# Node tables, input and result laid out by lane, the middle layer's node features kept in SBUF, and loads of 125 rows sent as 112 and 13

**Profile.** One profiled execution on the slowest core, in us unless ns is written; L12 is line 12 of the kernel. 1 busy time (PEld: TensorE's weight loads), 2 busy tenths in 40 slices (PEclk: granted clock), 3 DMA queues, 4 the chain that ended last, 5 costly groups with the idle time before them and its releaser, 6 DMA issues.

```text
span 3670.8 us, 116264 instructions
## 1 busy us (share of the span) xinstructions
PE 3195.4 (87%) x39555; PEld 2981.3 (81%) x39555; DVE 2326.9 (63%) x5347; ACT 1633.9 (45%) x2155; POOL 2031.5 (55%) x2300
## 2 busy tenths in 40 slices
PE   0238999999999999788888978999999889999995
PEld 0227988888888888677777868999999879999995
DVE  7569998888888888688888563333333333333334
ACT  0132678788999999678888641000000310000000
POOL 7651234455666666434434236666666666766763
PEclk9869999999999999899999889999999999999997
DMA  2561345555666666577777439999999799999996
GB/s 92 102 64 43 154 192 227 196 227 225 236 250 247 238 255 234 206 215 238 234 233 235 147 87 323 402 403 402 402 402 402 267 326 402 402 402 402 402 402 226
DMA packets 321231, 967.64 MB, mean 264 GB/s; under 512 B 145402, under 2 KB 238594, under 8 KB 262238
## 3 DMA queue, kind: packets, MB, share of 16 engines
q1 hardware_dynamic: 274386, 893.02, 65.6%
q0 software_dynamic: 46784, 73.84, 6.9%
HBM read 700.07 MB, written 269.81 MB: 264 GB/s over the span
## 4 chain that ended last, share of the span: by engine, by line
PE 63%; DVE 14%; issue 9%; POOL 5%; DVEq 5%; DMA 3%; ACT 1%; POOLq 0%; SPq 0%; ACTq 0%
PE ps L1079 47%; PE ps L1102 11%; DVE union L781 5%; PE ps L1071 3%; DVE union L894 3%; DVE abuf L905 3%; POOL abuf L1189 2%; DVEq L905 1%; DVEq L444 1%; PE ps L1158 1%; POOL union L1189 1%; POOL acc L1177 0%; DMA msg<-y_tab,idx 0%; DMA abuf<-x_pad 0%; DVEq L903 0%
## 5 line engine op out<-in xcount | busy, mean ns | idle before, releaser
L1242 POOL DMA_INDIRECT msg<-y_tab,idx x1368 | 1540.9, 1126 | 1034.7 <-ACT idx L1359 657.0
L1079 PE MATMUL ps<-union,abuf 128*128 128x192 bf16 x14896 | 1265.3, 247 | 13.3 <-DVEq L758 10.2
L1079 PEld LDWEIGHTS ps<-union,abuf 128*128 128x128 f16 x14896 | 1229.9, 98 | 17.5 <-issue 10.6
L1380 ACT ACTIVATE abuf<-ps 128x784 f16<-128x784 f32 x1216 | 1001.1, 823 | 238.7 <-PE ps L1102 210.8
L781 DVE TENSOR_TENSOR union<-lane,union 128x1568 f16<-128x1568 f16 (+3 forms) x1440 | 949.8, 710 | 31.3 <-PE ps L1102 27.9
L1079 PE MATMUL ps<-early,abuf 128*128 128x195 bf16 x7546 | 853.4, 249 | 0.0
L1079 PEld LDWEIGHTS ps<-early,abuf 128*128 128x128 f16 x7546 | 677.1, 99 | 100.9
L1102 PE MATMUL ps<-union 128*128 128x392 f16 (+2 forms) x4288 | 689.8, 288 | 51.2 <-DVE union L781 50.0
L1359 ACT ACTIVATE idx<-src_g 128x6 int32 (+1 forms) x228 | 46.4, 204 | 1282.5 <-PE ps L1071 1281.1
L1149 PE MATMUL ps<-union 128*64 128x128 f32 x7280 | 448.8, 278 | 72.1 <-ACT union L1398 72.0
L1149 PEld LDWEIGHTS ps<-union 128*64 128x64 f32 x7280 | 395.1, 137 | 125.7 <-DVE abuf L905 110.5
(11 more groups left out here) (230 smaller groups left out, 1292.7 us busy)
## 6 DMA issues: line engine op xcount, KB each, us to landing
abuf<-a_dram SPq DMA_DIRECT2D x304, 1568.0 KB
a_dram<-abuf SPq DMA_DIRECT2D x76, 3136.0 KB
union<-in_edge_attr_dram SPq DMA_DIRECT2D x728, 160.0 KB, 2.8
msg<-y_tab,idx POOLq DMA_INDIRECT x1368
y_tab<-union SPq DMA_DIRECT2D x28, 336.0 KB, 2.9
y_tab<-early SPq DMA_DIRECT2D x7, 682.5 KB, 15.9
abuf<-x_pad SPq DMA_DIRECT2D x7, 448.0 KB, 6.2
abuf<-x_pad SPq DMA_DIRECT2D x14, 224.0 KB, 2.7
```

The costliest lines, as they stand in the source:

```text
L1079: last = nc.tensor.matmul(ps[:, bank, 0:3 * width_of[r]], abuf[:, buffer, hi * P:(hi + 1) * P], ycols[r][:, hi, :], start=hi == 0, stop=hi ...
L1242: pool.indirect_dma_start(msg[:, s, 0:3 * width_of[r]], None, y_tab[r], bass.IndirectOffsetOnAxis(ap=idx[:, s:s + 1], axis=0)).then_inc(ga ...
L1380: A.activation(abuf[:, j, :].rearrange("p (h w d) -> p w h d", w=WPB, d=WD) [:, w:w + 2, :, :], ps[:, w % 4:w % 4 + 2, 0:WIN].rearrange("p ...
```

**Old kernel.**

- median of 3 runs: 3671.97 us (3650.14 to 3688.0)
- the profiled execution: 3672.57 us, span on the core 3670.8 us
- granted TensorE clock, mean: 0.965
- busy share: PE / DVE / POOL / ACT: 87% / 63% / 55% / 45%
- the chain that ended last, by engine: PE 63%, DVE 14%, issue 9%, POOL 5%, DMA 3%
- DMA while rounds 1 and 2 load matrices: 402 GB/s in most slices
- DMA over the span: 264 GB/s

**Reference program.**

```python
# N = 12500 nodes, E = 400000 edges, all features 64 wide, float32
def gnn0(x):
    agg  = segment_sum(x[src], dst, N)
    mean = agg / maximum(degree(dst), 1)
    h = relu(concatenate([x, mean]) @ W_fc + b_fc)
    return h + x @ W_res + b_res

def conv(x, Wm, bm, We, be, Ws, bs):
    msg = x[src] @ Wm + bm + edge_attr @ We + be
    return segment_sum(msg, dst, N) + x @ Ws + bs

x1  = layernorm(x + gnn0(x))
h   = relu(conv(x1, Wm1, bm1, We1, be1, Ws1, bs1))
out = layernorm(x1 + conv(h, Wm2, bm2, We2, be2, Ws2, bs2))
```

**Patch.** The host hands `x` over as [128 lanes][98 blocks][64], padded, and undoes the same layout on the result. `y_tab` has the same order, and the gather indices are computed accordingly (lane times 98 plus block, in two halves of the columns). The copy of `x` into a padded DRAM table goes. `x1` is written a second time by VectorE, into free parts of `union` and `early`, and GpSimd reads it there ahead of round 2; the store to and the loads from `x1_tab` go. Loads and stores on 125 partitions become two, of 112 and of 13. The last scaling writes to `union` instead of in place, and the result is stored from there in four pieces.

```diff
+def by_lane(x):
+    import numpy as np
+    rows = np.zeros((BLOCKS * P, x.shape[1]), x.dtype)
+    rows[:x.shape[0]] = x
+    return np.ascontiguousarray(rows.reshape(BLOCKS, P, -1).transpose(1, 0, 2))
...
+        KEPT = 8 * NB
+        x1_head = union[:, YW:YW + KEPT * D].rearrange("p (b d) -> p b d", d=D)
+        x1_tail = early[:, BLOCKS * D:BLOCKS * D + (BLOCKS - KEPT) * D].rearrange("p (b d) -> p b d", d=D)
+        def x1_kept_of(i):
+            return x1_head[:, i * NB:(i + 1) * NB, :] if i * NB < KEPT else x1_tail[:, i * NB - KEPT:(i + 1) * NB - KEPT, :]
...
# VectorE: setup
-            step(V.tensor_single_scalar(rel_gf.bitcast(I32), rows_g, BITS, op=ALU.logical_shift_right))
-            step(V.tensor_tensor(by_step(rel_gf), by_step(rel_gf.bitcast(I32)), over(base_n, SG), ALU.subtract))
-            step(V.tensor_scalar(rel_gf, rel_gf, -1.0, float(P), ALU.max, ALU.min), "rel_g")
-            step(V.tensor_single_scalar(rows_g, rows_g, WIDE - 1, op=ALU.bitwise_and))
-            step(V.tensor_copy(src_gf, rows_g), "src_g")
+            lane_bits = P.bit_length() - 1
+            for c0, c1 in ((0, SG // 2), (SG // 2, SG)):
+                n, cols = c1 - c0, slice(c0 * P, c1 * P)
+                step(V.tensor_single_scalar(lane_of[:, 0:n * P], rows_g[:, cols], P - 1, op=ALU.bitwise_and))
+                step(V.tensor_scalar(block_of[:, cols], rows_g[:, cols], lane_bits, P - 1,
+                                     ALU.logical_shift_right, ALU.bitwise_and))
+                step(V.scalar_tensor_tensor(src_gf[:, cols], lane_of[:, 0:n * P], float(BLOCKS), block_of[:, cols],
+                                            ALU.mult, ALU.add), "src_g")
+                step(V.tensor_single_scalar(rows_g[:, cols], rows_g[:, cols], BITS, op=ALU.logical_shift_right))
+                step(V.tensor_tensor(by_step(rel_gf[:, cols]), by_step(rows_g[:, cols]), over(base_n[:, c0:c1], n),
+                                     ALU.subtract))
+                step(V.tensor_scalar(rel_gf[:, cols], rel_gf[:, cols], -1.0, float(P), ALU.max, ALU.min), "rel_g")
...
# VectorE: node stage ahead of round 1
                         if i >= 0:
                             dve.wait_ge(b_turn, k + 1)
-                            dve.wait_ge(x1_st[h], 16 * (i // 2 + 1))
                         V.tensor_tensor(pair_b[h][:, :, 0:D], feat[:, blk, :], wide_nb(rstd[:, blk]), ALU.mult)\
                             .then_inc(b_feat, 1)
+                        V.tensor_tensor(x1_kept_of(i + 2), feat[:, blk, :], wide_nb(rstd[:, blk]), ALU.mult)\
+                            .then_inc(x1_kept, 1)
...
# GpSimd: node stage ahead of round 2
-                            pool.wait_ge(n_in[h], 16 * (HALVES + i // 2 + 1))
-                            nc.gpsimd.tensor_tensor(bias_b[h], bias_b[h], nrows[h], ALU.add).then_inc(b_bias, 1)
+                            pool.wait_ge(x1_kept, i + 1)
+                            nc.gpsimd.tensor_tensor(bias_b[h], bias_b[h], x1_kept_of(i), ALU.add).then_inc(b_bias, 1)
...
# the DMA queue: setup
-            sp.dma_start(dsts[:, HALO:HALO + TW], dst.rearrange("(p c) -> p c", p=TP)).then_inc(stored[0], 16)
+            sp.dma_start(dsts[0:WHOLE, HALO:HALO + TW], dst_tiles[0:WHOLE, :]).then_inc(stored[0], 16)
+            sp.dma_start(dsts[WHOLE:TP, HALO:HALO + TW], dst_tiles[WHOLE:TP, :]).then_inc(s_dst, 16)
...
-            sp.dma_start(x_pad[0:N, :], x).then_inc(s_xpad, 16)
-            sp.dma_start(x_pad[N:NPAD, :], zpad[:, :]).then_inc(s_xpad, 16)
-            sp.dma_start(both_dram.rearrange("(p c) -> p c", p=TP), srcs).then_inc(s_both, 16)
+            sp.dma_start(both_tiles[0:WHOLE, :], srcs[0:WHOLE, :]).then_inc(s_both, 16)
+            sp.dma_start(both_tiles[WHOLE:TP, :], srcs[WHOLE:TP, :]).then_inc(s_both, 16)
-            y0_rows = y_tab[0].rearrange("(b p) c -> p b c", p=P)
+            y0_rows = y_tab[0].rearrange("(p b) c -> p b c", b=BLOCKS)
...
                     sp.dma_start(x_pairs[h].rearrange("p b (u d) -> p (b u) d", u=2),
-                                 x_rows[:, x_blocks(i + 2), :]).then_inc(x_in[h], 16)
+                                 x[:, x_blocks(i + 2), :]).then_inc(x_in[h], 16)
...
# the DMA queue: node stages
-                y_rows = y_tab[r].rearrange("(b p) c -> p b c", p=P)
+                y_rows = y_tab[r].rearrange("(p b) c -> p b c", b=BLOCKS)
-                    if i + 2 < NITER:
-                        h = i % 2
-                        if r == 1:
-                            sp.wait_ge(b_feat, i + 3)
-                            sp.dma_start(x1_rows[:, blocks_of(i + 2), :], pair_b[h][:, :, 0:D]).then_inc(x1_st[h], 16)
-                        else:
-                            if i >= 0 and r == 2:
-                                sp.wait_ge(b_bias, NITER + i + 1)
-                            sp.dma_start(nrows[h], rows[:, blocks_of(i + 2), :]).then_inc(n_in[h], 16)
...
# the DMA queue: after round 0, and the result
-                    sp.dma_start(dst_rows.bitcast(I32), dst.rearrange("(p c) -> p c", p=TP)).then_inc(s_lde, 16)
+                    sp.dma_start(dst_rows[0:WHOLE, :].bitcast(I32), dst_tiles[0:WHOLE, :]).then_inc(s_lde, 16)
+                    sp.dma_start(dst_rows[WHOLE:TP, :].bitcast(I32), dst_tiles[WHOLE:TP, :]).then_inc(s_lde, 16)
...
-                b0, b1 = part_blocks(n).start, min(part_blocks(n).stop, FULL)
-                sp.dma_start(out[b0 * P:b1 * P, :].rearrange("(b p) d -> p b d", p=P), feat[:, b0:b1, :]).then_inc(s_out, 16)
-            sp.dma_start(out[FULL * P:N, :], feat[0:REST, FULL, :]).then_inc(s_out, 16)
+                result = union[:, 0:BLOCKS * D].rearrange("p (b d) -> p b d", d=D)
+                sp.dma_start(out[:, part_blocks(n), :], result[:, part_blocks(n), :]).then_inc(s_out, 16)
```

More of the change, by code:

```diff
@@ L86, in step_constants @@
     return np.ascontiguousarray(np.stack([first.reshape(cols, P).T, offset.reshape(cols, P).T], axis=1))
+def by_lane(x):
[3 more added lines that the diff above has]
+    return np.ascontiguousarray(rows.reshape(BLOCKS, P, -1).transpose(1, 0, 2))
 def gnn_program(nc, step_c, x, src, dst, edge_attr, W_fc, b_fc, W_res, b_res,
                 Wm1, bm1, We1, be1, Ws1, bs1, Wm2, bm2, We2, be2, Ws2, bs2, out):
-    N, D = x.shape
+    N, D = N_NODES, x.shape[2]
     E = src.shape[0]
@@ L94, in gnn_program @@
     T = E // P
-    FULL, REST = N // P, N % P
-    NPAD = BLOCKS * P
     B0 = REGIONS[0][0]
@@ L114, in gnn_program @@
     TP, TC = 125, T // 125
+    WHOLE = 112
     EG = 5
@@ L150, in gnn_program @@
     assert 3 * CG >= 64 and 4 * CG >= BLOCKS
+    assert TP > WHOLE and WHOLE % 16 == 0 and BLOCKS <= P
     assert UNION >= YW >= BLOCKS * D and G * F1 <= 512 and 0 < GI <= ITERS and all(b <= 2 * GI or b - n >= 2 * GI for n, b in ((r[1], r[0] + r[1]) for r in REG)) and B0 >= 0 and DB % 2 == 0 and WPB % HB == 0
@@ L163, in sems @@
             return [sem(f"{name}{i}") for i in range(n)]
-        x_pad = nc.dram_tensor("x_pad", [NPAD, D], F32).ap()
-        x1_tab = nc.dram_tensor("x1_tab", [NPAD, D], F32).ap()
-        y_tab = [nc.dram_tensor(f"y_tab{w}", [NPAD, 3 * w], BF16).ap() for w in (F1, D)]
+        y_tab = [nc.dram_tensor(f"y_tab{w}", [P * BLOCKS, 3 * w], BF16).ap() for w in (F1, D)]
         y_tab.append(y_tab[1])
@@ L195, in gnn_program @@
         twofold = sb("twofold", [P, D])
-        zpad = sb("zpad", [P - REST, D])
         idx = sb("idx", [P, 2 * G], I32)
@@ L223, in gnn_program @@
         hot_c = union[:, 2 * CW:2 * CW + RINGS].bitcast(F16).rearrange("p (s c) -> p s c", s=RING)
+        KEPT = 8 * NB
+        x1_head = union[:, YW:YW + KEPT * D].rearrange("p (b d) -> p b d", d=D)
+        x1_tail = early[:, BLOCKS * D:BLOCKS * D + (BLOCKS - KEPT) * D].rearrange("p (b d) -> p b d", d=D)
+        assert YW + KEPT * D <= UNION and (2 * BLOCKS - KEPT) * D <= YW0
+        def x1_kept_of(i):
+            return x1_head[:, i * NB:(i + 1) * NB, :] if i * NB < KEPT else x1_tail[:, i * NB - KEPT:(i + 1) * NB - KEPT, :]
         y_of = [early[:, :], union[:, 0:YW], union[:, 0:YW]]
@@ L234, in gnn_program @@
         before_ct = af[:, HALO + 2 * TW:HALO + 2 * TW + CW]
-        rows_g, rel_gf = af[:, 0:SPAD].bitcast(I32), af[:, SPAD:2 * SPAD]
-        src_gf = af[:, 0:SPAD]
+        rows_g, block_of = af[:, 0:SPAD].bitcast(I32), af[:, SPAD:2 * SPAD].bitcast(I32)
+        rel_gf, src_gf = af[:, 0:SPAD], af[:, SPAD:2 * SPAD]
+        lane_of = accf[:, CW:CW + SPAD // 2].bitcast(I32)
+        assert SG % 2 == 0 and CW + SPAD // 2 <= BLOCKS * F1
         tmp_c = union[:, 2 * CW:3 * CW]
@@ L324, in gnn_program @@
         s_lde = sem("s_lde")
-        s_xpad = sem("s_xpad")
+        s_dst = sem("s_dst")
         s_g = sems("s_g", 3)
@@ L385, in gnn_program @@
         s_ones = sem("s_ones")
-        x1_st = sems("x1_st", 2)
+        x1_kept = sem("x1_kept")
         x_in = sems("x_in", 2)
@@ L503, in _ @@
             dve.wait_ge(stored[1], 16)
+            dve.wait_ge(s_dst, 32)
```

(73 more changed lines are left out.)

**After the run.** New time over old: 0.9971, so close to no change.

The changed kernel took 3664.06 us (median, 3645.09 to 3682.32) against 3672.62 us (3650.14 to 3692.36) for the kernel before in the same series: a ratio of 0.9971, 95% interval 0.9958 to 0.9984. It is faster by 0.3%, not by the 1.1% forecast, and outside the range.

The account below looks back on a forecast made before the run. TensorE and the matrix loads bound rounds 0, 1 and 2, untouched; the change acts in the joints between them. Savings of 12 + 9 + 5 + 6 + 2 + 5 = 39 us take 3671.97 to about 3633 us, 8 times in 10 between 3602 and 3658 us.

Parts of the forecast that it names:

- setup: Before round 0: the 13.66 us wait for x nearly goes with 3.5 KB runs, index arithmetic hides behind ScalarE's evictions; 12 us saved.
- the load of dst: Start of the edge stage: the 14.07 us wait for dst on 125 partitions becomes 5 us with 112 rows; 9 us saved.
- the last table stores: End of both node stages: the last store to the table shortens by about 1 us in each, 2 us in the sum.
- the end: After VectorE's last pass: a last piece in 6 KB runs takes about 4 of 9.4 us; 5 us saved.
- Ahead of round 1: Node stage: four x1 store waits, 13.7 us, go; an added VectorE pass costs 9 us in 14 groups; about 5 us saved.
- Ahead of round 2: Node stage: three waits of up to 4.3 us for x1 go, GpSimd's passes fill most of it; about 6 us saved.
- The way to the other side: Joints between rounds: VectorE and ScalarE set them, extra 9 us and some 7 us land on the path; about 3688 us.

**Why the prediction missed: a pass stretched by GpSimd, and waits in the chain that had no slack behind them.**

The forecast was 3633 us, 39 us saved, with 53% on a gain of over 1%. Measured were 3664.06 us and a ratio of 0.9971 (0.9958 to 0.9984); 8.4 us are saved between the two profiled spans. Of the six terms (setup 12, the load of dst 9, the stages ahead of rounds 1 and 2 5 and 6, the last table stores 2, the end 5) the two traces show 5.8, 5.5, -9.7, 0.4, 1.2 and 5.5 us, 8.7 us in all; that this is so near to 8.4 us is luck, as round 0 became 2.5 us longer and small gains elsewhere make up for it. The main cause is the node stage ahead of round 1. It was to become 5 us shorter and became 9.7 us longer (49.67 to 59.42 us), because keeping x1 on chip costs VectorE a second scaling pass in each of 14 groups, and VectorE and GpSimd hold each other up there. With x1 stored to DRAM and loaded again and all else changed, the stage took 48.92 us and the profiled span was 3653.9 us instead of 3662.4 us.

**Ahead of round 1: the pass was mis-sized.** The prediction priced the new pass at 0.64 us, taken from one instance of the pass beside it that had run just after a wait. The mean of that pass was already 859 ns in the kernel before, 12.0 us for 14, and in the changed kernel the scaling pass that was there (L761) and the new one (L763) take some 1.36 and 1.55 us in most groups. With GpSimd's two bias passes (L1241 and L1246) left out, both take 0.62 us and the stage takes 42.54 us; with the second pass left out, 46.99 us. So the pass costs 12.4 us here, not 9 us, as a lone 0.64 us would have it. The trace shows the turns: GpSimd's L1241 runs from 2179.20 to 2180.47 us, VectorE's L761 begins at 2179.59 us and ends at 2180.95 us, 0.5 us after it. The order counts too: VectorE's L777 had begun at 2179.05 us, ahead of L1241, and took 0.61 us. Passes that read PSUM (L770, L773) stay at 0.61 us. The Trainium skill says the same in "SBUF — State Buffer", section "Who interferes with whom": a VectorE instruction with two SBUF inputs contends with a GpSimd instruction that reads SBUF, and one with at most one SBUF input outside the 2-port modes does not. The passes here agree: 1152 ns for L761 (two SBUF inputs) against 613 ns for L770 (one of two in PSUM), and 618 ns for L761 with GpSimd quiet.

**Ahead of round 1: the saving was mis-sized too.** The prediction took four waits of 3.4 us in the chain, 13.7 us, as time that would go. VectorE's idle time for that store was 8.6 us in total. With neither store nor second pass the stage is only 2.7 us shorter than before (46.99 against 49.67 us), as GpSimd's passes go on stretching the scaling pass: its mean rose from 859 to 1155 ns, which takes back 4.1 us in 14 groups. A length in the chain is the length of the path, not its lead over the next path.

**Ahead of round 2: next to nothing was saved.** The prediction took three waits of up to 4.3 us for x1 as worth 6 us. The chain went through those loads, 11.9 us in all, but GpSimd's three passes of each group, about 3.6 us a group, ran beside them: it was busy for 47.6 of 55 us before and for 47.9 us after, and in the kernel before it idled only 2.6 us for the loads, ahead of the pass that adds x1 (count | busy us, mean ns | idle us before, and what ended it):

```profile
L1230 POOL TENSOR_TENSOR abuf<-abuf 128x448 f32<-128x448 f32 x14 | 16.3, 1162 | 3.4 <-DMA abuf<-x_tab 2.6
```

The stage took 53.6 us before, 53.2 us with x1 on chip, and 53.7 us with x1 loaded from DRAM but all else changed. The step that failed is the overlap: the prediction named GpSimd as nearly filling the stage and subtracted a gain all the same.

**Setup: the wait went out of the chain, and what came behind it took most of the gain.** The 13.66 us wait for x was to shrink by 12 us. The load that it waited for landed 5.3 us after its issue, and VectorE's idle time there fell from 17.22 to 9.28 us, by 7.9 us. VectorE had the codes that the count matrices are built from (the window codes) ready at 233.4 us instead of 248.3 us, 14.9 us earlier; the other 7 us are no gain of that wait, as VectorE had started 2.6 us earlier on a fetch that landed sooner, and 4.4 us come from GpSimd's memset, below. Only 5.8 us reached round 0. The prediction let the longer index arithmetic hide behind ScalarE's evictions; with the codes earlier, ScalarE was done with them at 253.5 us and idled 8.40 us for the positions of the left-over edges. The arithmetic could not start sooner, as it waits for an indirect fetch, and its first pass ran into GpSimd's memset (start us, us, engine, line, ...; the trace of the changed kernel):

```profile
234.76 9.93 POOL L1224 MEMSET abuf<- 128x11776 f16 x1
...
237.68 7.89 DVE L706 TENSOR_SCALAR acc<-abuf 128x1664 int32<-128x1664 int32 x1 [4.30 <-DMA abuf<-both_dram,gidx]
...
252.65 1.03 DVE L706 TENSOR_SCALAR acc<-abuf 128x1664 int32<-128x1664 int32 x1
```

The same pass takes 7.89 us beside the memset and 1.03 us without it. In the kernel before, the memset lay beside a pass over the window codes; the same rows there, and behind them that pass in the changed kernel, clear of the memset:

```profile
228.95 12.12 POOL L1201 MEMSET abuf<- 128x11776 f16 x1 [3.68 <-DVE early L675]
...
236.56 6.79 DVE L681 TENSOR_SCALAR acc<-acc 128x4352 f32<-128x4352 f32 x1
```

```profile
226.03 2.43 DVE L697 TENSOR_SCALAR acc<-acc 128x4352 f32<-128x4352 f32 x1
```

With the five old index passes put back, the pass beside the memset was another again and took 8.49 us, ScalarE idled 0.99 us, and round 0 began at 268.85 us instead of 276.33 us. That the arithmetic ends the setup is shown. That the memset makes a pass long is read from three traces, in each of which the pass beside it ends within 2.3 us of the memset's end; no run took the memset away.

**Edge stage: right in kind, 0.6 of the size.** The load of dst on 125 partitions was to fall from 14.07 to 5 us; it took 8.54 us, 5.5 us less and not 9. The rate of 402 GB/s, taken from the matrix loads, was not reached (the slices are 0.5 us, the first at 1530 us):

```profile
GB/s 401 401 50 25 50 0 0 0 0 0 16 333 77 358 358 256 205 384 307 358 230 282 51 0 0 0 0 0 0 0 0 0 0 0 0 0 0 0 0 0
```

The two pieces run from about 1535.5 to 1541.5 us, 267 GB/s on average, and 2 us more pass until the wait is over. So the term had the rate wrong and left out most of the time around the transfer. In the kernel before, the load moved 128 GB/s on average while it ran, in 20 slices of 0.625 us (the first slice shown begins at 1530 us again); the 114 GB/s of the forecast include the time around it:

```profile
GB/s 321 602 341 361 582 341 361 40 20 20 0 0 0 102 61 102 143 123 123 164 102 143 164 102 143 143 123 123 164 123 123 164 123 0 0 0 0 0 0 0
```

The direction fits the Trainium skill, "DMA: Bandwidth & Descriptors", section "Why a DMA increments its semaphore by 16 and not by 1": a transfer uses the largest number of engines up to 16 that divides the slowest dimension of both its sides, so 5 for 125 rows and 16 for 112. The trace agrees for the 125 rows: 128 GB/s is 0.32 of 402 GB/s, and 5/16 is 0.31. For the two pieces it agrees in direction alone: 267 GB/s are 2.1 times 128 GB/s, where an estimate from that rule, 16 engines for 5, gives 3.2 times.

**End: right.** The prediction let the last 9.4 us behind VectorE shrink to about 4 us; VectorE ends at 3658.43 us, the span at 3662.4 us, so 4.0 us are left. No run separates the longer runs of the result from the rest of the change. The last table store ahead of round 2 fell from 3.81 to 2.89 us, as forecast; ahead of round 1 it only fell from 3.82 to 3.50 us.

**The way to the other side** that the prediction named, VectorE's extra work landing on the path once the transfers are out of it, is what happened in setup and ahead of round 1. It got 4% together with all else that ends slower by over 1%; its price of 9 + 7 = 16 us was close to the measured 12.4 us (the second pass) and 7.5 us (the index arithmetic), but the savings elsewhere outweighed it.

Left open: round 0 itself took 2.5 us longer in the changed kernel (from its first matmuls in the chain to its last store, 1243.9 to 1246.3 us), where the prediction had nothing in the change touch it. With the old index arithmetic put back it took 1242.6 us (268.85 to 1511.47), in the other three runs 1246.1 to 1246.3 us. So it goes with the index arithmetic, or with the rows that the gathers then fetch, which that run changed too; which of the two is not shown.

**What to carry to other kernels.**

Before a wait in the chain is subtracted, add up the busy time per group of every engine in that loop: what is saved is the lead of the wait over the next of them, which was 2.7 us of 13.7 us here in one loop and 0.4 of 11.9 us in another. Price an added VectorE pass by the mean of its neighbours where it will run, with GpSimd's passes beside it, not by one instance; here the mean gives 12.0 us, one instance 9 us, and 12.4 us were measured. The stretch shows up as busy time (0.62 to 1.55 us), so no idle column points to it. A store by DMA from a buffer that exists anyway can be cheaper than a second pass on the engine that sets the loop: 48.92 us for the loop with the store, 59.42 us with the pass.

**What the runs showed of the hardware.**

The turn-taking of VectorE and GpSimd goes both ways: GpSimd's first bias pass of each group (L1241) takes 0.95 us on average in the stage ahead of round 2 and 1.27 us ahead of round 1, where it begins while VectorE's L777, a pass with two inputs in SBUF, is running. Alone, a scaling pass of VectorE takes 0.62 us; beside GpSimd's passes, 1.36 to 1.55 us.

The granted clock of TensorE can stay at half long after the work that it fell in. In all profiled executions it fell to 0.50 (1.2 GHz, the lower of its two levels) during the 196 float32 matmuls that fold the edge sums. In the changed kernel it was back at 1.00 from 2120 us on, in the loop of the first layer's products; in the run with the old index arithmetic it stayed at 0.50 from 2110 to 2160 us with the same matmuls, and TensorE became the limit there: 10.00 of 10.00 us busy with 49 matmuls, where the other execution ran 63 in 7.78 us. From the start of the fold to the last table store ahead of round 1 it took 172.8 us (2060.67 to 2233.45) against 156.0 us (2072.11 to 2228.14), 16.8 us more, which is twice what the whole change brought.
